# Where the bias of eight tiles is added: ahead of the update in the preparation, or behind it in the first unit

### Which function is being tuned?

```python
x = x + 0.5 * ffn0(layernorm(x))      # 6-bit weights, dequantised, + bias   ("quant")
x = x + s4_0(layernorm(x))            # long convolution, a Toeplitz product ("conv")
x = x + 0.5 * ffn0(layernorm(x))      # the third stage, "quant" again, same weights and bias
x = x + 0.5 * ffn1(layernorm(x))      # silu(x Wg) * (x Wu) @ Wd, F = 1376   (units 0 and 1)
x = x + s4_1(layernorm(x))            # "conv", inside units 1 and 2
x = x + 0.5 * ffn1(layernorm(x))      # units 2 and 3
```

### Which lines change?

For the eight quant items of the third stage on tiles 8 to 15, GpSimd no longer adds the bias in the preparation ahead of the update. It adds it behind the update, one tile in each of the first eight steps of unit 0, right after it has issued that step's other work. The update no longer waits for these biases; the statistics of these tiles for unit 1 wait for them in place of the update. The number of operations and their sizes stay the same.

```diff
             if source == "load":
                 eng.wait_ge(LOADS_OF_X[ITEMS[n].tile], 16)
+            elif source == "light" and bias_is_last(light_item(count - 1)):
+                eng.wait_ge(bias_added, quant_number(light_item(count - 1)) + 1)
             elif source == "light":
                 eng.wait_ge(light_updated, count)
...
+        def bias_is_last(n):
+
+            return ITEMS[n].kind == "quant" and n >= TILES and ITEMS[n].tile >= UTILES
+
+        def light_item(number):
+            return next(n for n in range(len(ITEMS)) if is_light(n) and ITEMS[n].number == number)
...
             def bias_step(n):
 
-                pool.wait_ge(norm_done, n + 1)
+                if bias_is_last(n):
+                    pool.wait_ge(light_updated, ITEMS[n].number + 1)
+                else:
+                    pool.wait_ge(norm_done, n + 1)
...
-                if n + BIAS_AHEAD < PRE and ITEMS[n + BIAS_AHEAD].kind == "quant":
+                if n + BIAS_AHEAD < PRE and ITEMS[n + BIAS_AHEAD].kind == "quant" and not bias_is_last(n + BIAS_AHEAD):
                     bias_step(n + BIAS_AHEAD)
...
+            last_biases = [n for n in range(PRE) if bias_is_last(n)]
             for u in range(UNITS):
                 for f in range(FT):
...
                     if k + 2 >= FT:
                         load_split(k + 2, LAST_OPERANDS, M3, w_last_in)
+                    if k < UTILES:
+                        bias_step(last_biases[k])
+                    if k == UTILES:
+                        pool.wait_ge(bias_added, 2 * TILES)
...
-                if ITEMS[n].kind == "quant":
+                if ITEMS[n].kind == "quant" and not bias_is_last(n):
                     dve.wait_ge(bias_added, quant_number(n) + 1)
```

### Where does the old version spend its time?

The page is one execution under the profiler, slowest core; times in us unless marked ns, Lnnn a source line. Parts: engine busy times, 40 slices in busy tenths (PEclk is TensorE's granted clock), DMA queues, the critical chain, the costliest instruction groups (busy, mean ns, idle before and its releaser), DMA issues.

```text
span 911.5 us, 11759 instructions
## 1 busy us (share of the span) xinstructions
PE 887.0 (97%) x4116; PEld 726.0 (80%) x4116; DVE 620.7 (68%) x1058; ACT 314.3 (34%) x517; POOL 366.9 (40%) x728
## 2 busy tenths in 40 slices
PE   9989999999999999999999999999999999999998
PEld 4767887778888877888888878888887778888876
DVE  7968778789999787655566795555657864554453
ACT  4523456534444353223132541313233511222211
POOL 6964458823223344323243462323244532222211
PEclk9989999999999999999999999999999999999999
DMA  9200000056666875655556565654546657566445
GB/s 331 92 1 1 1 1 2 0 231 223 243 261 249 290 247 162 207 151 162 167 145 184 175 175 151 193 167 146 184 130 205 193 157 243 177 199 208 127 150 173
DMA packets 41358, 148.27 MB, mean 163 GB/s; under 512 B 3538, under 2 KB 3794, under 8 KB 39892
## 3 DMA queue, kind: packets, MB, share of 16 engines
q0 software_dynamic: 29040, 100.93, 36.8%
q1 hardware_dynamic: 12260, 46.59, 13.6%
HBM read 117.36 MB, written 30.15 MB: 162 GB/s over the span
## 4 chain that ended last, share of the span: by engine, by line
PE 80%; DVE 7%; POOL 7%; issue 3%; DMA 2%; ACT 1%; POOLq 0%; DVEq 0%; ACTq 0%
PE front L1446 15%; PE front L1447 15%; PE front L1448 15%; PE acc L1400 7%; PE acc L1402 7%; PE acc L1401 7%; PE front L468 2%; DMA down_weights<-saved_down 2%; PE acc L1328 2%; PE acc L1329 2%; PE acc L1327 2%; POOL x_rows L777 2%; DVE hidden_lo L1230 2%; POOL rstd L450 2%; PE front L1329 1%
## 5 line engine op out<-in xcount | busy, mean ns | idle before, releaser
L1446 PE MATMUL front<-row_operands_hi,weight_operands 128*128 128x512 f32 x616 | 242.2, 393 | 2.0 <-DVE snapshots L1190 1.8
L1448 PE MATMUL front<-row_operands_hi,weight_operands 128*128 128x512 f32 x616 | 240.6, 391 | 0.0
L1447 PE MATMUL front<-row_operands_lo,weight_operands 128*128 128x512 f32 x616 | 240.5, 390 | 0.0
L1400 PE MATMUL acc<-down_weights,hidden_hi 128*128 128x512 f32 x352 | 140.2, 398 | 7.0 <-DMA down_weights<-saved_down 4.7
L1190 DVE TENSOR_TENSOR snapshots<-front,snapshots 128x512 f32<-128x512 f32 x132 | 91.0, 689 | 78.9 <-PE front L1448 77.3
L1446 PEld LDWEIGHTS front<-row_operands_hi,weight_operands 128*128 128x128 f32 x616 | 116.1, 188 | 27.2 <-DVE weight_operands L603 2.2
L1402 PE MATMUL acc<-down_weights,hidden_lo 128*128 128x512 f32 x352 | 137.4, 390 | 0.0
L1401 PE MATMUL acc<-down_weights,hidden_hi 128*128 128x512 f32 x352 | 137.2, 390 | 0.0
L1448 PEld LDWEIGHTS front<-row_operands_hi,weight_operands 128*128 128x128 f32 x616 | 116.1, 188 | 24.5
L1447 PEld LDWEIGHTS front<-row_operands_lo,weight_operands 128*128 128x128 f32 x616 | 116.0, 188 | 23.4
L816 POOL DMA_DIRECT2D weight_operands<-saved_weights x66 | 48.6, 736 | 188.4 <-PE front L1448 173.2
(11 more groups left out here) (177 smaller groups left out, 1352.5 us busy)
## 6 DMA issues: line engine op xcount, KB each, us to landing
weight_operands<-saved_weights POOLq DMA_DIRECT2D x33, 1280.0 KB, 6.3
down_weights<-saved_down POOLq DMA_DIRECT2D x77, 512.0 KB, 4.0
saved_weights<-weight_operands SPq DMA_DIRECT2D x11, 1792.0 KB, 7.3
weight_operands<-saved_weights POOLq DMA_DIRECT2D x33, 512.0 KB, 4.3
raw_weights<-wgu SPq DMA_DIRECT2D x11, 512.0 KB, 3.8
saved_down<-down_weights SPq DMA_DIRECT2D x11, 512.0 KB, 3.4
x_rows<-x_in SPq DMA_DIRECT2D x3, 1024.0 KB, 12.2
raw_down<-wdown SPq DMA_DIRECT2D x11, 256.0 KB, 2.9
```

Source lines behind the costliest of these rows:

```text
L1400: T.matmul(acc[r][:], hh, wh, start=(f == 0), stop=False)
L1446: T.matmul(o, wh, xh, start=(j == 0), stop=False)
L1447: T.matmul(o, wh, xl, start=False, stop=False)
L1448: last = T.matmul(o, wl, xh, start=False, stop=(j == 1))
```

### How long did it take before?

| what | before |
|---|---|
| time, median of 3 executions | 908.54 us (908.04 to 910.14) |
| the profiled execution: its own time, its span | 913.25 us, 911.5 us |
| TensorE, VectorE, ScalarE, GpSimd busy | 887.0, 620.7, 314.3, 366.9 us |
| granted TensorE clock, mean | 0.994 |
| first product of unit 0 starts | 185.38 us |
| first sum on VectorE of unit 0, step 0 (line 1190) starts | 188.52 us |
| step 1 of unit 0: M4 starts, M3 starts | 208.56, 209.92 us |
| step 2 of unit 0: M1 starts, M2 starts | 211.28, 212.64 us |
| GpSimd busy, of 6 us, in 152 to 158, 158 to 164, 164 to 170, 170 to 176 us | 5.53, 5.53, 5.60, 5.69 us |
| VectorE and GpSimd busy in 218 to 230 us | 10.90, 3.80 us |

### Did it help?

The kernel needs nearly the same time, 0.45% less.

The changed kernel takes 906.48 us (median of 19 executions, 903.06 to 908.24), the kernel before 910.14 us in the same session (19 executions, 906.70 to 914.06). The ratio is 0.9955, with a 95% interval of 0.9942 to 0.9968: it is faster by 0.45%, some 4.1 us (the two medians are 3.7 us apart), and the whole interval lies on the faster side.

What follows compares the result with a forecast made beforehand. GpSimd was taken to limit the preparation's last 25 us, then TensorE's transpose. From 908.5 us, 3.0 us came off for the earlier start and 1.7 us came back in seven steps: 907.2 us, range 904.8 to 910.2.

Steps and rivals of the forecast that it cites:

- GpSimd as the limit: Last 25 us of the preparation: GpSimd is busy 5.5 to 5.7 of every 6 us and limits it.
- the late norm: Preparation, norm at 173.23: GpSimd's late reciprocal deviations hold ScalarE for 2.52 us; five moved biases lie ahead of this point.
- The size of the earlier start, 3.0 us: End of the preparation: of 3.5 us gained together, TensorE can use about 3.0 us.
- VectorE's pair sums: Preparation, at 175.44 after 2.76 us of idling: they start about 2.5 us earlier, TensorE's transpose being the next limit.
- the collision of the last two biases with the weight sums: At 181.32: two biases stretch the sum beside them from about 0.4 to 1.40 us; without them 1.0 us goes.
- a wait of 0.9 us in front of the first unit: Before 185.38: TensorE waits 0.9 us, usable besides its own products ending some 2.1 us earlier.
- The cost in the steps, 1.7 us: Unit 0's steps: the bias holds line 1222's product some 0.6 us, next M1 starts about 0.25 us late; seven steps, 1.7 us.
- ahead of it: Slower case, 0.12 for slower: bias precedes the waiting split, ending 1.25 us later; M1 loses about 0.9 us in seven steps; 913 us.
- has room: Step 0 of unit 0: it can take the bias's delay without cost, so only seven steps pay.

### Why was the prediction right in its direction and too small?

Predicted were 907.2 us with a range of 904.8 to 910.2, as 908.5 us less 3.0 us for an earlier start of the first unit plus 1.7 us in its steps, with no difference (0.46) a little likelier than faster (0.42). Measured were 906.48 us against 910.14 before, a ratio of 0.9955 (0.9942 to 0.9968). That 907.2 and 906.48 us lie so close is in part luck: the sum set out from 908.54 us, a median of three executions, and the kernel before took 910.14 us in the comparison. The gain was forecast as 1.3 us and came out at 4.1.

The main cause of the measured gain is that TensorE no longer waits in the preparation for normalised tiles that GpSimd's biases made late. Before, two such waits of 0.33 and 1.75 us stretched the way from one transpose to the next to 0.92 and 2.35 us; after, these take 0.44 and 0.53 us, 2.3 us less together, and the changed kernel starts the first unit 2.37 us earlier (50.67 against 53.04 us behind ScalarE's copies of the first pair, the mark from which all profiles are counted). With the first six biases moved alone the start came 1.87 us earlier and the kernel took 907.0 us; with the last two alone it came 0.10 us earlier and the kernel took 909.0 us, against 909.6 before; and with 2.45 us of TensorE work put back ahead of the unit the changed kernel took 910.4 us, a ratio to before of 1.0009 (0.9992 to 1.0027). The rest of the gain lies in the first two steps of the unit and between units 2 and 3, and is told below.

**GpSimd as the limit: right.** The prediction said that five of the moved biases stood ahead of the late norm that TensorE waits for. They did (at 1.25 us each they make 6.25 us and not the 5 us of the prediction, which changes nothing, as another limit takes over first): GpSimd went from working 5.5 to 5.7 of every 6 us to idling 2.94 us for VectorE's statistics.

**The size of the earlier start, 3.0 us: too large, and for a wrong reason.** The prediction added 2.5 us from VectorE's pair sums and 1.0 us from the collision of the last two biases with the weight sums, and let TensorE use 3.0 of it: 2.1 us of its own waits and a wait of 0.9 us in front of the first unit, at 185.38 us. That last wait did not exist: in the trace of before the last product starts at 184.99, the first product of the unit at 185.24, 0.25 us apart. The 185.38, which the table of the kernel before also gives for this product, stands in a list of the longest pieces of the chain, which leaves short ones out. The pair sums came 1.86 us earlier, not 2.5, and set nothing: the start was set by TensorE's waits for normalised tiles and its own products behind them. Hence the collision was worth nothing alone: with only these two biases moved the sum fell from 1.40 to 0.43 us and the start moved by 0.10 us. It is worth 0.50 us once the other six are gone, because only then does TensorE wait for the split weights.

**The cost in the steps, 1.7 us: the mechanism was right, the size nearly.** The bias took its turn behind the split, as predicted, and not ahead of it; it delayed VectorE's product on SBUF alone by 0.38 us (1.07 against 0.69), not by 0.6, and a step lasts 0.16 us longer, not 0.25. But step 0, for which the prediction said that it "has room", had none: it lost 0.35 us (12.51 against 12.16), steps 0 and 1 together 0.57 us. In all the biases cost 1.36 us, by the profile of a kernel that leaves them out. Made earlier in the step, straight behind GpSimd's product for the second half of the hidden values, the same eight biases cost nothing that the profile shows: 12.24 us a step. The Trainium skill, page "SBUF — State Buffer", section "SBUF: two separate sides", says that a VectorE operation with two SBUF inputs and a GpSimd operation that reads SBUF exclude each other for the length of an instruction. This trace agrees: the bias stretched from 1.29 to 2.02 us behind the split, the product from 0.69 to 1.07 us behind the bias, while a sum with a PSUM operand kept its 0.68 us.

**What the sum left out: the clock behind step 0.** This is the main step that failed: the predicted gain of 1.3 us was only the start less the cost, which the profiles put at 1.0 us, and 4.1 us were measured. In all three profiles of the kernel before the granted clock falls to half (1.2 GHz) behind an idle of TensorE of 1.8 us in step 0, so that seven or eight matmuls start 0.43 us apart in place of 0.23, and steps 0 and 1 last 25.93 us together. In the eight profiles of the other kernels the clock stays at 2.4 GHz behind the same idle; without biases in these steps they last 24.32 us. So 1.6 us go or come with the clock, and 1.04 us of it remain after the biases' 0.57 us. The trace of the kernel before shows the fall (0.80 of full clock from 194 to 200 us), and the sum has no term for it.

What separates the two cases is where the idle lies against the clock's changes before it. Every profile has a stretch at half clock that ends between 56 and 61 us. Counted from that end, the idle of step 0 begins 133.9, 134.0 and 134.5 us later in the three profiles with the fall; 131.7 to 132.9 us later in the five without it in which at least six biases are gone from the preparation; and 135.1 to 135.5 us later in the other three (two biases moved alone, twice, and the changed kernel with the work put back). So the fall follows the place in time, and moved biases as such do not prevent it: the change took the idle out of that place by starting the unit earlier. No run moves the idle alone, so this is read from eleven profiles and not tested by one.

**Also left out: the way from unit 2 to unit 3.** It takes 49.95, 51.61 and 49.85 us (from ScalarE's copy in the last step of unit 2 to that in the first of unit 3) in the profiles of before and 48.5 to 48.9 us in all others. The 51.61 hold another fall to half clock, from 712.6 to 716.0 us, behind a wait of 1.95 us for a transfer; the waits there are 1.4 to 1.85 us in the other ten profiles, and none of these has the fall. What all three share begins with VectorE's first split of the second hidden half, which meets GpSimd. In the first profile of before:

```profile
698.84 0.69 DVE L1190 TENSOR_TENSOR snapshots<-front,snapshots 128x512 f32<-128x512 f32 x1 [0.25 <-issue]
...
702.08 2.44 DVE L1230 TENSOR_TENSOR hidden_lo<-second_hidden,hidden_hi 128x512 fp32r<-128x512 f32 x1 [0.43 <-ACT hidden_hi L937]
```

and in the kernel after, where VectorE comes first and GpSimd's product follows:

```profile
693.23 0.67 DVE L1207 TENSOR_TENSOR snapshots<-front,snapshots 128x512 f32<-128x512 f32 x1
...
696.57 0.69 DVE L1247 TENSOR_TENSOR hidden_lo<-second_hidden,hidden_hi 128x512 fp32r<-128x512 f32 x1 [0.55 <-ACT hidden_hi L954]
...
697.38 1.29 POOL L849 TENSOR_TENSOR second_hidden<-gate_up 128x512 f32<-128x512 f32 x1
```

TensorE then waits 0.53 to 0.55 us for VectorE's update of `x_rows` in each profile of before and not in this one. The lateness starts four operations ahead of the split: in all three profiles of before VectorE idles 0.25 us in front of the sum at 698.84, with nothing that it waits for in the profile, and in the other eight this sum follows without a pause. No code there is touched by the change, but VectorE's program is shorter by some waits in every changed kernel. Whether that moves such a pause was not tried.

**What stays open.** By the profiles alone the change is worth 2.4 us at the start, 1.0 us in steps 0 and 1, and at least 1.1 us between units 2 and 3, less 0.8 us in the other steps: about 3.7 us, near the 4.1 us measured. But of the two middle terms the first rests on where the idle lies in the profiled executions, and of the second only its start is known, the pause of 0.25 us. Two biases moved alone had a profile free of both losses twice, and still a median of 909.0 us, 0.09% under before (0.9974 to 1.0009); the profiled executions, 906.6 and 907.9 us, lay under that median. The changed kernel with 2.45 us of TensorE work put back ahead of unit 0 lost 0.54% against the changed one (1.0009 against 0.9955), some 4.9 us, twice that work, which its profile does not show either. Both figures would fit if the clock's fall came in most of the timed executions of these two kernels: an estimate from the profiles then gives 0.7 us under before for the first (0.1 us at the start and 1.2 us between units 2 and 3, less 0.6 us for its two biases; measured 0.8) and 4.1 us lost for the second (2.45 us of work and 1.6 us with the clock; measured 4.9). No profile of these two holds the fall, so this is argued, not shown.

### What carries over to other kernels?

Before pricing an earlier start, list the waits of the engine that sets it, and take a gap from two neighbouring rows of its full timeline, not from a list of long pieces: the earlier start here was 2.37 us, and 2.3 us of it were the two waits. Work moved on GpSimd is paid by what VectorE does beside it: the same eight operations cost 1.36 us beside operations on SBUF alone and nothing that a profile shows beside sums from PSUM, so choose the place in the step, not only the step. When a profile shows a fall of the clock next to the change, give it a term and a chance of its own, and profile the kernel before more than once.

### What did the runs show of the hardware that was not expected?

- The same idle of TensorE of 1.8 us, behind the same products, was followed by half the clock in three profiles of one kernel and in none of eight of its relatives, three of which had the unit start within 0.2 us of the same place behind the first pair's copies. Counted from the clock's own last change the cases part: the idle began 133.9 to 134.5 us behind it where the clock fell, and 131.7 to 132.9 or 135.1 to 135.5 us behind it where it did not. The Trainium skill, page "TensorE: Matmul & The Clock Gate", section "What's actually happening", says that the activity monitor runs free of the kernel, so that the moment of a change depends on how the two happen to lie. The eleven profiles are in line with this: what parts them is the place of the idle against the clock's changes and not its length (1.79 to 1.82 us in all).
- Single executions of the kernel before spread over 7 us (906.7 to 914.1), while the steps of a unit repeat to 0.01 us from profile to profile. A good part of the spread lies in the first 134 us: the way to the first pair's copies took 130.1 to 133.9 us in eleven profiles, though no kernel had a change ahead of them. It goes with the stretch at half clock that ends between 56 and 61 us: 130.1 to 131.1 us where it lasts some 3 us (four profiles), 132.2 to 133.9 us where it lasts some 7 or 10 us (seven profiles).
